# Last attention: GpSimd scales and rounds the values of two chunks with one instruction

**Trace summary.** The page is one execution under the profiler, slowest core; times in us unless marked ns, Lnnn a source line. Parts: engine busy times, 40 slices in busy tenths (PEclk is TensorE's granted clock), DMA queues, the critical chain, the costliest instruction groups (busy, mean ns, idle before and its releaser), DMA issues.

```text
span 647.3 us, 11703 instructions; the slowest of 8 cores (637.8 to 647.3 us)
## 1 busy us (share of the span) xinstructions
PE 588.9 (91%) x4343; PEld 317.0 (49%) x4343; DVE 426.9 (66%) x736; ACT 394.9 (61%) x696; POOL 261.6 (40%) x252
## 2 busy tenths in 40 slices
PE   5987999999999898999999999948899999998897
PEld 2564545464565344444444444423455555555443
DVE  1367555141214349889888888869899999998542
ACT  3235342752543265777777777631899999998731
POOL 2000010000150003445445445535798998899500
PEclk9999897999999699999999999969999999999999
DMA  7963450009921211445455355296344443448103
GB/s 208 281 169 71 115 147 0 2 27 260 216 56 47 83 48 48 143 162 175 140 170 179 126 181 176 87 209 180 97 120 121 120 119 102 121 117 316 53 0 102
DMA packets 51049, 82.51 MB, mean 127 GB/s; under 512 B 5950, under 2 KB 37823, under 8 KB 50994
## 3 DMA queue, kind: packets, MB, share of 16 engines
q1 hardware_dynamic: 50994, 81.77, 44.0%
HBM read 63.27 MB, written 18.49 MB: 126 GB/s over the span
## 4 chain that ended last, share of the span: by engine, by line
PE 43%; DVE 23%; issue 21%; DMA 5%; ACT 4%; POOL 4%; SPq 0%; POOLq 0%; ACTq 0%; DVEq 0%
PE banks L1372 10%; PE banks L1698 10%; PE banks L1730 5%; DVE k_whole L1538 5%; DVE k_scale L1533 4%; DVE x_largest L1852 3%; DVE x_r8T L1866 2%; PE banks L1741 2%; PE banks L623 2%; DVE k_rest L1548 2%; PE banks L628 2%; PE banks L1382 2%; DMA w_down<-in_f_w_down 2%; DVE k_inv L1535 2%; PE banks L637 2%
## 5 line engine op out<-in xcount | busy, mean ns | idle before, releaser
L1372 PE MATMUL banks<-k_wkv,k_ctx 128*125 128x512 f32 x384 | 170.4, 593 | 1.3 <-ACT banks L1435 1.3
L1810 ACT ACTIVATE x_steps<-banks,x_bias,q_pair_scale 112x1000 uint16<-112x1000 f32 x96 | 113.6, 1183 | 27.0 <-DVE x_bias L1859 18.0
L1852 DVE TENSOR_REDUCE x_largest<-banks 112x1 f32<-112x500 f32 x192 | 122.3, 675 | 9.7 <-PE banks L1698 8.6
L1698 PE MATMUL banks<-x_kS,q_qS 96*112 96x500 bf16 x384 | 111.4, 386 | 10.1 <-DMA x_kS<-k_parts 6.6
L1372 PEld LDWEIGHTS banks<-k_wkv,k_ctx 128*125 128x125 f32 x384 | 69.6, 188 | 78.7 <-issue 77.5
L1514 POOL TENSOR_TENSOR k_k<-k_scale,k_whole 125x1536 f32<-125x1536 f32 x16 | 44.9, 2807 | 104.4 <-DVE k_whole L1543 95.4
L1844 POOL TENSOR_SCALAR values<-x_v_steps 125x256 f16<-125x256 f32 x72 | 77.7, 1079 | 6.3
L1839 POOL TENSOR_TENSOR x_v_steps<-values,k_row 125x256 f32<-125x256 f32 x96 | 68.4, 723 | 15.3 <-DVE values L1877 15.3
L1508 POOL TENSOR_TENSOR k_part<-k_rest,k_part 128x750 bf16<-128x750 f32 x32 | 50.1, 1567 | 55.8 <-ACT k_part L1454 55.8
L1698 PEld LDWEIGHTS banks<-x_kS,q_qS 96*112 96x112 bf16 x384 | 42.3, 130 | 37.7 <-DVE x_largest L1852 12.5
L1730 PE MATMUL banks<-ident,x_steps 112*128 112x112 bf16 x768 | 53.3, 212 | 7.8 <-DVE x_r8T L1866 4.6
(11 more groups left out here) (288 smaller groups left out, 871.0 us busy)
## 6 DMA issues: line engine op xcount, KB each, us to landing
x_kS<-k_parts SPq DMA_DIRECT2D x48, 375.0 KB, 3.7
k_parts<-k_part SPq DMA_DIRECT2D x47, 375.0 KB, 3.6
k_ctx<-in_all_ctxT SPq DMA_DIRECT2D x16, 750.0 KB, 5.6
w_in<-in_f_w_in SPq DMA_DIRECT2D x20, 384.0 KB
w_down<-in_f_w_down SPq DMA_DIRECT2D x20, 192.0 KB
w_in<-in_f_w_in SPq DMA_DIRECT2D x10, 352.0 KB
w_in<-in_f_w_in SPq DMA_DIRECT2D x6, 512.0 KB
w_down<-in_f_w_down SPq DMA_DIRECT2D x10, 176.0 KB
```

The costliest lines, as they stand in the source:

```text
L1372: last = nc.tensor.matmul(self.kv_ps[t // 2 % self.PAIR_RING][:, t % 2, :], self.ctx[s % self.CTX_RING][:, c, j * KP:(j + 1) * KP], self.w ...
L1698: return self.P.nc.tensor.matmul(bank, self.queries.qS[:, g // self.NC, :], slot[:, at:at + KC], start=True, stop=True)
L1810: nc.scalar.activation(self.steps[g % 2][:, 0:self.CHUNK].rearrange("p (k n) -> p k n", k=2), self.score_ps[g % 2], ACT.Exp, bias=self.bia ...
L1852: nc.vector.tensor_reduce(self.largest[:, p % 2, 2 * c + k:2 * c + k + 1], self.first_bank(g, k), X_AXIS, ALU.max).then_inc(self.max_done, 1)
```

**Old kernel.**

| | before |
|---|---|
| time, median of 3 runs | 660.57 us (650.99 to 694.44) |
| time of the profiled execution | 649.04 us |
| its span, slowest core | 647.3 us |
| PE / PEld busy | 588.9 us (91%) / 317.0 us (49%) |
| DVE busy | 426.9 us (66%), 736 instructions |
| ACT busy | 394.9 us (61%) |
| POOL busy | 261.6 us (40%), 252 instructions |

**Reference program.**

```python
def _fq_sym(x, axis):
    s = jnp.max(jnp.abs(x), axis=axis, keepdims=True) / 127.0
    s = jnp.maximum(s, 1e-08)
    q = jnp.clip(jnp.round(x / s), -127.0, 127.0) * s
    return x + jax.lax.stop_gradient(q - x)
...
q = _fq_sym(q, axis=-1)
k = _fq_sym(k, axis=-1)
v = _fq_sym(v, axis=2)
attn = jnp.einsum('bhqd,bhkd->bhqk', q, k)
attn = jax.nn.softmax(attn.astype(jnp.float32), axis=-1)
attn = _fq_unsigned(attn, axis=-1)
out = jnp.einsum('bhqk,bhkd->bhqd', attn, v)
```

**Patch.**

`v_steps` holds two chunks. GpSimd scales the values of two chunks with one instruction (48 instead of 96) and rounds them with one (36 instead of 72). VectorE rounds each fourth group of two (12 roundings of 125x512 instead of 24 of 125x256). The counts of the semaphores are by groups of two. One wait is new, of GpSimd for all of `part2_done`, which GpSimd's own earlier instructions count up.

```diff
--- before.py
+++ after.py
@@ -1641,7 +1641,7 @@
         self.early_free = keys_ring[:, (last_first - free) * width:(last_first + 1) * width].bitcast(FP32)
 
         self.v8 = keys.values[0:KP].bitcast(FP16).rearrange("p (n h x d) -> p n h x d", h=self.PAIRS, x=2, d=2 * HD)[:, :, :, 0, :]
-        self.v_steps = [s.sb(f"v_steps{r}", [KP, self.TILES, 2 * HD]) for r in range(2)]
+        self.v_steps = [s.sb(f"v_steps{r}", [KP, 2 * self.TILES, 2 * HD]) for r in range(2)]
         self.steps = [s.sb(f"steps{r}", [S2, self.CHUNK + self.SPARE], U16) for r in range(2)]
         self.r8T = [s.sb(f"r8T{r}", [KP, self.TILES * S2], U16) for r in range(self.STEPS_RING)]
         self.out, self.o = s.sb("out", [P2, 2, S2]), s.sb("o", [S2, 2, 128])
@@ -1823,25 +1823,31 @@
 
         return g % 8 not in self.VECTOR_COPIES and g + self.AHEAD < self.PAIRS * self.NC
 
+    def values_of(self, w):
+
+        p, c = divmod(2 * w, self.NC)
+        return slice(c * self.TILES, (c + 2) * self.TILES), p
+
     def wait_rounded(self, engine, g):
 
-        by_vector = g // self.BY_VECTOR + 1
+        by_vector = g // 2 // self.BY_VECTOR + 1
         engine.wait_ge(self.v8_done, by_vector)
-        wait(engine, self.v8_by_pool, g + 1 - by_vector)
+        wait(engine, self.v8_by_pool, g // 2 + 1 - by_vector)
 
     def gpsimd(self, pool):
         P, nc = self.P, self.P.nc
         pool.wait_ge(self.keys.row_ready, 1)
-        for g in range(self.PAIRS * self.NC):
-            p, c = divmod(g, self.NC)
-            if g >= 2:
-                self.wait_rounded(pool, g - 2)
-            nc.gpsimd.tensor_tensor(self.v_steps[g % 2][:], self.keys.v32[:, c * self.TILES:(c + 1) * self.TILES, p * 2 * HD:(p + 1) * 2 * HD],
-                                    self.keys.row[:, p * 2 * HD:(p + 1) * 2 * HD].unsqueeze(1).broadcast_to([KP, self.TILES, 2 * HD]), ALU.mult)\
+        pool.wait_ge(self.keys.part2_done, 2 * self.keys.SLABS)
+        for w in range(self.PAIRS * self.NC // 2):
+            tiles, p = self.values_of(w)
+            if w >= 2:
+                self.wait_rounded(pool, 2 * (w - 2))
+            nc.gpsimd.tensor_tensor(self.v_steps[w % 2][:], self.keys.v32[:, tiles, p * 2 * HD:(p + 1) * 2 * HD],
+                                    self.keys.row[:, p * 2 * HD:(p + 1) * 2 * HD].unsqueeze(1).broadcast_to([KP, 2 * self.TILES, 2 * HD]), ALU.mult)\
                 .then_inc(self.v_scaled, 1)
-            if g % self.BY_VECTOR != 0:
-                pool.wait_ge(self.v_scaled, g + 1)
-                nc.gpsimd.tensor_scalar(self.v8[:, c * self.TILES:(c + 1) * self.TILES, p, :], self.v_steps[g % 2][:], ROUND, -ROUND, ALU.add, ALU.add)\
+            if w % self.BY_VECTOR != 0:
+                pool.wait_ge(self.v_scaled, w + 1)
+                nc.gpsimd.tensor_scalar(self.v8[:, tiles, p, :], self.v_steps[w % 2][:], ROUND, -ROUND, ALU.add, ALU.add)\
                     .then_inc(self.v8_by_pool, 1)
 
     def maxima(self, dve, g):
@@ -1870,11 +1876,12 @@
             nc.vector.tensor_scalar(self.sums_by_group[:, h], self.sums_ps, 1.0 / self.STEP, None, ALU.mult).then_inc(self.sums_taken, 1)
 
         def rounded_values(g):
-            p, c = divmod(g, self.NC)
-            if g % self.BY_VECTOR != 0:
+            w = g // 2
+            if g % 2 or w % self.BY_VECTOR != 0:
                 return
-            dve.wait_ge(self.v_scaled, g + 1)
-            nc.vector.tensor_scalar(self.v8[:, c * self.TILES:(c + 1) * self.TILES, p, :], self.v_steps[g % 2][:], ROUND, -ROUND, ALU.add, ALU.add)\
+            tiles, p = self.values_of(w)
+            dve.wait_ge(self.v_scaled, w + 1)
+            nc.vector.tensor_scalar(self.v8[:, tiles, p, :], self.v_steps[w % 2][:], ROUND, -ROUND, ALU.add, ALU.add)\
                 .then_inc(self.v8_done, 1)
 
         chunks = self.PAIRS * self.NC
```

**Forecast.** It took the chain of waits through TensorE's scores and transposes and VectorE's maxima as the bound, not GpSimd. With GpSimd's saving off the chain and some 0.8 us from VectorE's roundings, it forecast 650.5 us against 651.0, range 643 to 661.

**Outcome.** Change in run time: +1.0%.

| | before | after |
|---|---|---|
| time, median of 7 runs each, side by side | 649.29 us (644.06 to 694.44) | 656.58 us (652.12 to 668.86) |
| ratio, 95% interval | | 1.0102 (1.0068 to 1.0137) |
| time of the profiled execution | 649.04 us | 652.12 us |
| its span, slowest core | 647.3 us | 650.3 us |
| PE / DVE / ACT busy | 588.9 / 426.9 / 394.9 us | 592.1 / 428.7 / 394.0 us |

The ratio leaves out executions in which one die of the chip ran slower than the other; the medians hold all runs. The kernel became slower by 1.0%, about 6.6 us of 649. That is within 2%, but it is clear of the forecast of no change.

What follows compares the result with a forecast made beforehand.

Steps and rivals of the forecast that it cites:

- the forecast of no change: Whole kernel: likeliest case 650.5 us against a lowest run of 651.0 us before; chance 0.93 of staying within 2%.
- GpSimd is not the limit, so little follows from it: Last attention: no engine's wait for GpSimd's values is recorded, so the change mostly lightens an engine off the chain of waits.
- 26 us less for GpSimd: 48 scalings and 36 roundings fewer, with a fixed part near 306 ns, save about 26 us of GpSimd, none on the chain.
- 0.8 us less for VectorE: 12 wide roundings of 432 ns replace 24 of 293 ns, saving 1.8 us, of which some 0.8 us reaches the end.
- The supply stays ahead: Between VectorE roundings GpSimd needs at most 8.7 us for its scalings and roundings, while eight chunks take about 13 us.
- The way to slower: Undivided wide VectorE rounding between copies and maxima: 12 times 293 ns lose 3.5 us, giving 654.5 us; slower by over 2%: 0.04.
- The faster side: If GpSimd's traffic stretches VectorE's 675 ns maxima, a sixth less of it gives 1 to 3 us; faster by over 2%: 0.03.

**Why the prediction was wrong.**

The main cause of the measured 1.0% is a wait of VectorE that no semaphore shows. Once for each pair of heads VectorE multiplies 112 maxima with the query's scale, for the bias on which ScalarE's exponential waits. Both inputs lie in SBUF, and the instruction waits until a GpSimd scaling that runs beside it has ended. Before the change, from the second pair on, it met GpSimd 0.39 or 0.52 us after the start of a rounding and took 160 ns. After it, at every second pair of heads, it met a scaling of 1.26 us and took 1.10 us. With that multiplication given one tensor input, and all else of the change kept, it took 0.21 us and the kernel was at 1.0026 (0.9999 to 1.0053) of before. With the scalings alone cut back to one chunk each it was at 0.9991 (0.9959 to 1.0022). These waits, and a fall of TensorE's clock that follows the last of them, make 4.9 of the 6.6 us on the median core.

The prediction said 650.5 us, no change, against a measured ratio of 1.0102 (1.0068 to 1.0137). Its range in microseconds, 643 to 661, held the median of 656.6 us, but that is the width of the range: nothing in its sum led to a slower kernel.

**GpSimd is not the limit, so little follows from it.** Half right. No semaphore wait for GpSimd appeared, before or after. The failed step is the one from there to the sum: "about 26 us of GpSimd, none of it on the chain" was taken to mean that GpSimd's instructions can't harm. They can without a semaphore: four multiplications grew from 0.16 to 1.10 us, and each ended 13 to 21 ns after the scaling beside it. The Trainium skill, "SBUF — State Buffer", section "SBUF: two separate sides", says that a VectorE instruction with two SBUF inputs and a GpSimd instruction that reads SBUF exclude each other for the whole instruction. For the scalings the trace agrees. For the roundings, which read SBUF too, it agrees in part only. Eleven multiplications that began 7 to 449 ns after the start of a wide rounding of 1.92 us, all of them the first of their core, ended 0.62 us after that start, and three in narrow roundings of 1.07 us ended 0.41 us after the start. Those that began later took 0.16 us with the rounding still running. There the measurement decides.

**26 us less for GpSimd.** Too much. The wide scaling took 1260 ns, not 1140, and the wide rounding 1923 ns, not 1852; the busy time fell by 15.9 us. The prediction took the fixed part of a GpSimd instruction, 306 ns, from an instruction of other shape. For the scaling it is 2 x 723 - 1260 = 186 ns. GpSimd had slack for this, but each wide scaling is longer by 120 ns in which it can hold VectorE.

**0.8 us less for VectorE.** Right in size. The wide rounding took 417 ns, against an estimate of 432. In the changed kernel each of the three intervals between multiplications that no slow one begins is shorter by 0.27 us (19.82 against 20.09 us), 0.8 us together. With the one-input multiplication, which itself costs 0.05 us more each time, the six intervals from the second pair to the last were still 0.46 us shorter. That the roundings made this gain was not tested apart.

**The supply stays ahead.** The prediction held that GpSimd would scale and round early enough. Right: GpSimd's wait grew to 27.0 us, and no wait of TensorE for values is recorded.

**The way to slower.** It named an undivided VectorE rounding at 12 times 293 ns. The rounding cost nothing: it was still wide in the two kernels in which the loss shrank or went. The stretch of VectorE work that did grow was another, 4 times 0.95 us. With an idle instruction of 0.88 us put in its place in the kernel before, the kernel took 1.0071 (1.0035 to 1.0108) times as long.

**The faster side.** It named 1 to 3 us, a size that it did not work out, should GpSimd's traffic be what stretches VectorE's maxima. They took 674 ns after and 675 before, so nothing was gained there.

**What was missing.** The clock. The prediction had no term for it. The last of the four waits lengthens TensorE's pause before the last pair from 1.23 to 1.95 us, and on 7 of 8 cores the granted clock then falls from 2.4 to 1.2 GHz, on one of them for about 10 us. The tail, which is the stretch from the last multiplication to the end of the chunks, takes 21.5 us instead of 18.6, of which 0.95 us is the wait itself. One idle instruction in the last pair of the kernel before also made it 21.0 us and the clock fell on 7 of 8 cores. With that one wait taken from the changed kernel, by one tensor input in the last pair alone, the tail took 19.07 us.

Added up for the median core: 2.0 us from the second pair to the last (three waits of 0.95 us less 0.8 us gained), 0.95 us for the last wait and 1.9 us at the lower clock, 4.9 us in all. The rest of the 6.6 us was not traced. That the long multiplication is VectorE waiting, and not a slower multiplication, is read from the ends that coincide; which port or queue holds it was not seen.

**What to carry to other kernels.**

An engine with slack can still stop a neighbour. When GpSimd's instructions are made longer, look for short VectorE instructions with two SBUF inputs that others wait for, and see what GpSimd is doing as they start. Where the second input is one number per partition, give it as the scalar operand; here that cost 0.05 us and no scaling held it. Merging instructions also changes the rhythm in which two engines meet, so a collision that the trace of before does not show may come with every second round. And a stop ahead of a stretch in which TensorE has little work can cost more than its length: here the last one, of 0.95 us, cost 2.9.

**What was not expected of the hardware.**

- A VectorE multiplication of 112x1 with two SBUF inputs took 1.10 us beside a GpSimd multiplication of 125x512 and ended with it. GpSimd's rounding of 125x512, 1.92 us long, held it only until 0.62 us after its start, and that of 125x256, 1.07 us long, until 0.41 us. Why scaling and rounding differ is open; spans of GpSimd in a profile are rough.
- The same product with the scale as a per-partition scalar took 0.21 us in all eight pairs, beside a scaling or not.
- GpSimd's instructions of 512 elements cost 1260 and 1923 ns where twice 256 cost 1446 and 2158 ns, a fixed part of only 186 and 235 ns.
- With TensorE's pause at 1.95 to 2.15 us the clock fell behind it on 30 of 32 cores, and at 1.08 to 1.23 us on 9 of 32, over the eight profiles.
